# Softmax sums of a cross attention inverted through a 128x32 layout, maxima one step earlier and sent two steps earlier, and side work moved between the steps of a batch

## The chip, the cores and the metric

The kernel runs on one core of one Trainium2 chip. The metric is the device time in microseconds (us) of one execution. Its engines are TensorE (PE, with PEld for its weight loads), VectorE (DVE), ScalarE (ACT), GpSimd (POOL) and SyncE (SP), and 16 DMA engines. ACTq and SPq are the instructions with which ScalarE and SyncE issue DMAs.

## The reference, cut to what matters

A gated cross attention over 16 batch elements, and then six layers of a local transformer:

```python
x = x + tanh(g_xattn) * cross(layernorm(x), ctx, ctx, mask)          # x (16, 256, 128), ctx (16, 1601, 128)
x = x + tanh(g_ffn) * local_transformer(layernorm(x))                 # 6 layers; the change leaves them alone

def cross(q, k, v, mask):                                             # 16 heads of 8
    qh, kh, vh = heads(q @ w_q + b_q), heads(k @ w_k + b_k), heads(v @ w_v + b_v)
    scores = where(mask, -1e9, qh @ kh.T / sqrt(8))                   # (256, 1601) for each head
    return (softmax(scores) @ vh) @ w_o + b_o
```

All of it is computed in 32-bit accuracy; a head is only 8 wide. So the kernel splits each of q and k into three bf16 parts, and one product over 72 rows (9 pairs of parts by 8) gives a head's scores.

## The kernel before, in words

The cross attention is `cross_phase`, some 1,960 of the 5,907 us; the rest is `ffn_phase`, which the change does not touch.

**Batch, turn, step.** `iteration(cur, nxt, prev, base)` works on three batch elements at once: it attends for `cur`, projects and prepares `nxt`, and finishes `prev`. A batch has 4 turns (q = 0 to 3), one for each group of 4 heads, and a turn has 13 steps (kt), one for each tile of 128 keys (the last has 65). The text writes a step as (turn, step), so (1, 12) is the last step of turn 1. The row loop `rows` runs two iterations per pass, with a back edge after it.

**A step on TensorE.** First one or two units of the pass that seeks maxima: scores of 128 queries by 1,024 or 577 keys into `b_s` (line 741), for the heads of a coming turn. Then the scores of this turn's 4 heads, transposed, into `b_e`: the mask through an identity product (line 755) and two products each (line 759), whose operand holds the 72 rows and 3 more, which carry minus the maximum of each query. ScalarE takes the exponential (line 441). Then the values product of the step before, `products` (line 661), into `b_pv`; its ninth column is the softmax sum. Last, if the table `uses` names one for this step, a side product into the bank `b_p`: projections of keys (k), values (v) and queries (q), means and variances of the two layer norms, the maxima's transpose (max), the broadcast of the sums to a head's rows (sums), and the output projection (out). One side product waits for the reader of the one before.

**Maxima.** VectorE takes the row maxima of each unit (line 514). At step TURN (7) of turn q it combines them (line 593), TensorE transposes them (680), VectorE negates (527), GpSimd splits them into three bf16 parts (`max_parts`, lines 362 to 371), and at step 10 ScalarE issues three DMAs that put them into `q_op` (line 485). The first mask product of turn q + 1 waits for their landing (`mrow_in`).

**Sums.** After the last turn VectorE keeps `b_pv` in `u4` (`keep_u`, line 636). In turn 0 of the next iteration the 4 heads' sums are broadcast over 128 rows by two products (716), copied to `ru` (568), inverted by four reciprocals of 128x256 (602), and multiplied into `u4` (608); the output projection reads the result (722).

**Loads.** SP issues all other DMAs in one order: at the end of the last turn `k_op[3]` of the coming batch (9 DMAs of 8 rows, line 264), then the two loads of x, then, once y1 and xn of `prev` are there, their stores (292, 295), then `k_scr` (the key parts to DRAM, 302), from it `k_op[0]` (9 DMAs), `q_scr` (312), from it the query operand `q_op` (9 DMAs, 321), `k_op[1]`, the next contexts (254) and masks (257, 258), and `k_op[2]`. A wait in this order holds all that stands behind it. The heads' maxima units of turn 0 of `nxt` start at (2, TURN) and need `k_op[0]` and `q_op`.

## Time and profile before

| | |
|---|---|
| median of 3 runs | 5908.12 us (5897.64 to 5935.22) |
| the profiled execution | 5908.96 us, span 5907.2 us |
| busy over the span | PE 5563.4 us (94%), DVE 3640.7 (62%), ACT 4018.5 (68%), POOL 2651.1 (45%) |
| mean granted TensorE clock | 0.976 |

In the columns of the profile, a group is one line of the kernel on one engine with its tile; "idle before" is how long the engine had nothing to do ahead of it, and the arrow names what ended that. In a timeline each row begins with its start in us from the span's start and its duration. A busy TensorE is not TensorE at its peak, since the ends of matmuls are modelled.

### The profile page before, as it was taken

The numbers are of one execution on the slowest core, as the hardware profiler recorded it, in microseconds if no ns is written. First come the engines' busy times: TensorE is split into PE (matmuls) and PEld (weight loads), VectorE is DVE, ScalarE is ACT, GpSimd is POOL, SyncE is SP. The second block draws the span as 40 slices with busy tenths as digits, with TensorE's granted clock in tenths as the row PEclk, the third lists the DMA queues.
The fourth block names the chain that finished last, engine by engine and source line by source line (L and its number), as shares of the span: only waits on it lengthen the run. The fifth ranks groups of instructions, "written<-read, shape, count | busy, mean of one in ns | idle before, by whom it ended". The sixth has DMA issues, their size and how long they took to land.

```text
span 5907.2 us, 162346 instructions
## 1 busy us (share of the span) xinstructions
PE 5563.4 (94%) x51848; PEld 3300.2 (56%) x51848; DVE 3640.7 (62%) x8009; ACT 4018.5 (68%) x10790; POOL 2651.1 (45%) x2280
## 2 busy tenths in 40 slices
PE   5999999999999969999999999999999999999997
PEld 2444444444444446666666666666666666666665
DVE  3666666666666546665666666666666566666664
ACT  2555555555544548887888788877888788878886
POOL 2211122111211046665666556655666566656663
PEclk9999999999999989999999999999999999999999
DMA  3343333433334133333333333333333333333332
GB/s 79 64 76 59 63 56 72 76 62 63 56 68 70 28 117 98 100 99 101 100 96 100 97 106 97 96 101 106 97 96 97 107 98 95 96 110 97 96 96 79
DMA packets 146289, 512.26 MB, mean 87 GB/s; under 512 B 31996, under 2 KB 48252, under 8 KB 127404
## 3 DMA queue, kind: packets, MB, share of 16 engines
q1 hardware_dynamic: 144300, 506.02, 32.8%
q8 instruction: 260, 4.26, 0.3%
q14 instruction: 193, 1.58, 0.1%
q10 hardware_dynamic: 1536, 0.40, 0.0%
HBM read 223.41 MB, written 30.68 MB: 43 GB/s over the span
## 4 chain that ended last, share of the span: by engine, by line
PE 44%; ACT 12%; issue 5%; DVE 2%; ACTq 0%; POOL 0%; DMA 0%; SPq 0%; DVEq 0%; POOLq 0%
PE b_qk L1433 9%; PE b_c L1474 6%; PE b_o L1392 5%; PE b_pt L1372 5%; ACT probs L1135 5%; PE b_sc L1360 4%; PE b_nv L1408 3%; PE b_qk L1444 3%; PE b_sc L1351 2%; ACT L1174 2%; ACT L78 2%; PE b_c L1504 2%; PE b_nv L1504 1%; ACT ln_n L1100 1%; PE b_c L1479 1%
## 5 line engine op out<-in xcount | busy, mean ns | idle before, releaser
L441 ACT ACTIVATE eT<-b_e 128x512 f32<-128x512 f32 (+1 forms) x1664 | 907.7, 594 | 966.4 <-PE b_e L759 961.0
L1135 ACT ACTIVATE probs<-b_sc,nb,rq 128x96 f32<-128x96 f32 (+1 forms) x3072 | 1324.7, 449 | 21.0 <-DVE nb L1268 19.8
L514 DVE CUSTOM_DVE_ANT_0 junk<-b_s,mq 128x1024 bf16<-128x1024 f32 (+1 forms) x1024 | 1000.4, 991 | 447.6 <-PE b_s L741 422.2
L1063 POOL TENSOR_TENSOR probs<-probs,rsums 128x512 f32<-128x512 f32 (+1 forms) x768 | 716.7, 933 | 716.2 <-DVE rsums L1204 708.2
L1259 DVE TENSOR_REDUCE b_sc<-b_sc 128x4 f32<-128x512 f32 (+1 forms) x768 | 486.4, 633 | 804.7 <-PE b_sc L1360 804.5
L1122 ACT ACTIVATE probsT<-b_pt 128x512 f32<-128x512 f32 x768 | 456.1, 594 | 564.3 <-PE b_pt L1372 558.8
L1433 PE MATMUL b_qk<-xs,weights 128*128 128x256 f32 x3072 | 751.5, 388 | 71.8 <-POOL xs L1055 40.2
L755 PE MATMUL b_e<-mk,identb 128*128 128x512 bf16 (+1 forms) x1664 | 654.6, 393 | 45.7 <-DMA q_op<-mp 34.1
L759 PE MATMUL b_e<-q_op,k_op 75*128 75x256 bf16 (+1 forms) x3328 | 658.5, 280 | 0.0
L1433 PEld LDWEIGHTS b_qk<-xs,weights 128*128 128x128 f32 x3072 | 561.8, 193 | 162.4 <-ACT sq L1149 49.4
L1135 ACT ACTIVATION_READ_ACCUMULATOR probs<-b_sc,nb,rq 128x1 f32 x3072 | 643.5, 209 | 0.9 <-issue 0.9
L1392 PEld LDWEIGHTS b_o<-probsT,v 128*64 128x64 f32 x9216 | 371.6, 137 | 439.1 <-issue 269.5
L1238 DVE TENSOR_TENSOR rot_s<-b_qk,rot_tab 128x512 f32<-128x512 f32 x768 | 526.4, 685 | 121.2 <-PE b_qk L1433 118.4
L1032 POOL TENSOR_TENSOR kT<-kT,rot_p 128x1024 f32<-128x1024 f32 x192 | 454.8, 2369 | 263.3 <-DMA rot_p<-rot_s 261.3
L741 PE MATMUL b_s<-k_op,q_op 72*128 72x512 bf16 (+1 forms) x2048 | 517.3, 351 | 41.7 <-issue 27.3
L661 PE MATMUL b_pv<-eT,vx 128*9 128x256 f32 x6656 | 532.7, 393 | 4.0 <-ACT eT L441 4.0
L1149 ACT ACTIVATE sq<-b_qk 128x512 f32<-128x512 f32 x768 | 450.1, 599 | 126.6 <-DVE kT L1244 66.3
L1392 PE MATMUL b_o<-probsT,v 128*64 128x64 f32 (+1 forms) x9216 | 517.2, 248 | 15.8 <-ACT probsT L1122 6.8
L1372 PE MATMUL b_pt<-ident,probs 128*128 128x128 f32 x3072 | 506.3, 288 | 0.0
L759 PEld LDWEIGHTS b_e<-q_op,k_op 75*128 75x128 bf16 (+1 forms) x3328 | 339.4, 102 | 271.9 <-issue 33.4
L1040 POOL TENSOR_TENSOR kT<-kT,rkb 128x1024 f32<-128x1024 f32 x192 | 452.0, 2354 | 60.8 <-DMA rkb<-rk_scr 60.8
L1032 POOL TENSOR_TENSOR qT<-qT,rot_p 128x1024 f32<-128x1024 f32 x192 | 453.8, 2363 | 35.4 <-POOL xs L1072 20.9
(133 smaller groups left out, 8343.8 us busy)
## 6 DMA issues: line engine op xcount, KB each, us to landing
rot_p<-rot_s SPq DMA_DIRECT2D x768, 256.0 KB, 2.4
rkb<-rk_scr SPq DMA_DIRECT2D x192, 512.0 KB, 6.2
k_op<-k_scr SPq DMA_DIRECT2D x576, 100.1 KB
v<-v SPq DMA_DIRECT2D x192, 256.0 KB, 3.7
k_scr<-kp SPq DMA_DIRECT2D x48, 400.2 KB, 3.4
ctxT<-in_ctx SPq DMA_DIRECT2D x17, 800.5 KB, 19.9
weights<-in_ffn_w SPq DMA_DIRECT2D x24, 512.0 KB, 5.3
q_op<-q_scr SPq DMA_DIRECT2D x144, 64.0 KB
```

The lines of the kernel that those rows point to most:

```text
L441: nc.scalar.activation(eT[0:n, g % 2, i * 512:(i + 1) * 512], b_e[i][0:n, :], ACT.Exp).then_inc(s["e_ready"], 1)
L514: nc.vector.tensor_tensor_reduce(junk[:, half, 0:n], b_s[u % 2][:, 0:n], mq[:, p, qt, half * 1024:half * 1024 + n], 1.0, LOWEST, ALU.add, ...
L661: last = nc.tensor.matmul(b_pv[32 * h:32 * h + DK + 1, 0:S], vx[0:n, p, kt, 4 * q + h, :], eT[0:n, g % 2, h * S:(h + 1) * S], start=(kt == ...
L755: nc.tensor.matmul(b_e[i][0:n, :], identb[0:n, 0:n], mk[0:n, p, kt, :].unsqueeze(1).to_broadcast([n, 2, S]), start=True, stop=False, skip_ ...
L759: last = nc.tensor.matmul(b_e[i][0:n, j * S:(j + 1) * S], k_op[q][0:MROW + 3, 2 * i + j, kt * P:kt * P + n], q_op[0:MROW + 3, p, 4 * q + 2 ...
L1032: nc.gpsimd.tensor_tensor(dst, dst, rot_p[:, i % 2, :].rearrange("p (j t) -> p j t", j=4), ALU.add).then_inc(s["sum_ready"], 1)
L1063: nc.gpsimd.tensor_tensor(pu, pu, rsums[:, u % 2, :].unsqueeze(2).to_broadcast([P, 4, w]), ALU.mult).then_inc(s["pn_ready"], 1)
L1135: last = nc.scalar.activation(probs[:, t, k % 2, 2 * e + h, c0:P], b_sc[:, 512 * e + h * w:512 * e + (h + 1) * w], ACT.Exp, bias=nb[:, k % ...
L1238: nc.vector.tensor_tensor(per_block(rot_s[:, q % 2, 512 * (i % 2):512 * (i % 2 + 1)]), per_block(src), rot_tab[:, tab + 1, :].unsqueeze(1) ...
L1372: last = nc.tensor.transpose(b_pt[:, i * P:(i + 1) * P], probs[:, t, u % 2, i, :], ident[:, :])
L1392: last = nc.tensor.matmul(b_o[r, o0 + q0:o0 + q1], v[:, p, tile, vc], probsT[:, u % 2, c + q0:c + q1], start=True, stop=True, skip_group_c ...
L1433: last = nc.tensor.matmul(b_qk[:, 512 * (i % 2) + x * S:512 * (i % 2) + (x + 1) * S], weights[:, c0:c0 + P], xs[:, p, :], start=True, stop ...
```

## The change

- `TURN` goes from 7 to 6: the maxima of a turn are combined at step 6, and ScalarE sends them at TURN + 2 = 8 instead of 10.
- The reciprocals leave the broadcast layout. SP now stores the 4 rows of sums of `u4` to DRAM (`sum_scr`), loads them as 128x32 (`r_sum`), VectorE takes one reciprocal of 128x32 at (0, 3) after a wait for that load, SP stores it (`inv_scr`) and loads it back as 4 rows (`r_row`). The broadcast products read `r_row`, at (0, 8) and (0, 9) instead of (0, 1) and (0, 2), and VectorE multiplies them from the bank into `u4`'s copy, in one instruction each.
- The side products stand at other steps: keys at 1 to 4 instead of 3 to 6, out at 11 instead of 8, the mean and variance of y in turn 1 instead of turn 0, q and the values a step later. The first key part is taken at (0, 5) instead of (0, 7), the second at (0, 11) instead of (0, 10), xn is computed at (1, 5) instead of (1, 3). GpSimd takes the maxima of turn 0 ahead of the keys' first difference.
- The last values product of a batch, and the copy of its result, move behind the first scores of the next batch.

```diff
-TURN = 7
+TURN = 6
...
             if prev:
-                at += [(0, 1, "sums", 0), (0, 2, "sums", 1), (0, 8, "out", 0), (0, 10, "mean_y", 0),
-                       (0, 12, "var_y", 0)]
+                at += [(0, 8, "sums", 0), (0, 9, "sums", 1), (0, 11, "out", 0), (1, 0, "mean_y", 0),
+                       (1, 3, "var_y", 0)]
             if nxt:
-                at += [(0, 3, "k", 0), (0, 4, "k", 1), (0, 5, "k", 2), (0, 6, "k", 3), (0, 9, "mean_q", 0),
-                       (0, 11, "var_q", 0), (1, 1, "q", 0), (1, 3, "v", 0), (1, 5, "v", 1), (1, 9, "v", 2),
-                       (1, 11, "v", 3), (3, TURN, "max", 3)]
+                at += [(0, 1, "k", 0), (0, 2, "k", 1), (0, 3, "k", 2), (0, 4, "k", 3), (0, 10, "mean_q", 0),
+                       (0, 12, "var_q", 0), (1, 2, "q", 0), (1, 4, "v", 0), (1, 8, "v", 1), (1, 10, "v", 2),
+                       (1, 12, "v", 3), (3, TURN, "max", 3)]
...
                     sp.dma_start(xb[:, :], ins["xin"][:, b, :]).then_inc(s["xb_in"], 16)
+
+                    sp.wait_ge(start_in, 48)
+                    sp.wait_ge(s["u_kept"], count("u_kept", b, 4))
+                    sp.dma_start(sum_scr, u4[DK:P:32, :, :].rearrange("h q t -> h (q t)")).then_inc(s["sum_out"], 16)
+                    sp.wait_ge(start_in, 48)
+                    sp.wait_ge(s["sum_out"], count("sum_out", b, 16))
+                    sp.dma_start(r_sum[:, :], sum_scr.rearrange("h (x c) -> (h x) c", c=32)).then_inc(s["sum_in"], 16)
+                    sp.wait_ge(start_in, 48)
+                    sp.wait_ge(s["inv_ready"], count("inv_ready", b, 1))
+                    sp.dma_start(inv_scr.rearrange("h (x c) -> (h x) c", c=32), r_inv[:, :]).then_inc(s["inv_out"], 16)
+                    sp.wait_ge(start_in, 48)
+                    sp.wait_ge(s["inv_out"], count("inv_out", b, 16))
+
+                    sp.wait_ge(start_in, 48)
+                    sp.wait_ge(s["un_ready"], count("un_ready", b, 2, back=1))
+                    sp.dma_start(r_row[DK:P:32, :, :].rearrange("h q t -> h (q t)"), inv_scr).then_inc(s["inv_in"], 16)
...
-                        if kt == 10:
+                        if kt == TURN + 2:
...
                     elif kind == "sums":
                         b = prev[0]
-                        dve.wait_ge(s["un_ready"], count("un_ready", b, j + 1, back=1))
-                        nc.vector.tensor_copy(ru[:, 2 * j:2 * j + 2, :], b_p[:, :].rearrange("p (q t) -> p q t", q=2)
-                                              ).then_inc(s["sums_kept"], 1)
+                        dve.wait_ge(s["t1_ready"], count("t1_ready", b, 1, back=1))
+                        nc.vector.tensor_tensor(ru[:, 2 * j:2 * j + 2, :], u4[:, 2 * j:2 * j + 2, :],
+                                                b_p[:, :].rearrange("p (q t) -> p q t", q=2), ALU.mult
+                                                ).then_inc(s["un_ready"], 1)
...
-                        if prev and q == 0 and 3 <= kt <= 6:
+                        if prev and q == 0 and kt == 3:
 
                             b = prev[0]
-                            dve.wait_ge(s["sums_kept"], count("sums_kept", b, 2))
-                            nc.vector.reciprocal(ru[:, kt - 3, :], ru[:, kt - 3, :]).then_inc(s["ru_ready"], 1)
-                        if prev and q == 0 and kt in (5, 7):
-                            j = (kt - 5) // 2
-                            b = prev[0]
-                            dve.wait_ge(s["ru_ready"], count("ru_ready", b, 2 * j + 2))
-
-                            nc.vector.tensor_tensor(ru[:, 2 * j:2 * j + 2, :], u4[:, 2 * j:2 * j + 2, :],
-                                                    ru[:, 2 * j:2 * j + 2, :], ALU.mult).then_inc(s["un_ready"], 1)
+                            dve.wait_ge(s["sum_in"], count("sum_in", b, 16))
+                            dve.wait_ge(s["inv_out"], count("inv_out", b, 16, back=1))
+                            nc.vector.reciprocal(r_inv[:, :], r_sum[:, :]).then_inc(s["inv_ready"], 1)
                         if cur and kt == 0 and q > 0:
                             keep_u(dve, cur, q - 1)
+                        if prev and kt == 0 and q == 0:
+                            keep_u(dve, prev, 3)
...
-                        if prev and at == (1, 3):
+                        if prev and at == (1, 5):
                             b = prev[0]
                             dve.wait_ge(s["lrsy_ready"], count("lrsy_ready", b, 1))
...
-                        pe.wait_ge(s["u_kept"], count("u_kept", b, 4))
-                        last = nc.tensor.matmul(b_p[:, :], w_sb[:, XW_S:XW_S + P], u4[:, 2 * j:2 * j + 2, :],
+                        pe.wait_ge(s["inv_in"], count("inv_in", b, 16))
+                        last = nc.tensor.matmul(b_p[:, :], w_sb[:, XW_S:XW_S + P], r_row[:, 2 * j:2 * j + 2, :],
                                                 start=True, stop=True)
...
                             if g:
-                                products(*divmod(g - 1, KT))
+                                products(cur, *divmod(g - 1, KT))
+                        if prev and (q, kt) == (0, 0):
+                            products(prev, 3, KT - 1)
...
-                if cur:
-                    products(3, KT - 1)
```

VectorE in the loop's first iteration, steps (0, 2) and (0, 3), before: the maxima of one unit each (on `b_s`), the copy of the second half of the sums, and the first reciprocal of 128x256.

```order
L514 ISA junk,smax<-b_s0,mq 128x1024 [waits s_done,s_max]
L514 ISA smax 128x1
...
L567 REGISTER_ALU [waits bank_filled]
L568 COPY ru<-b_p 128x512 [waits un_ready]
L514 ISA junk,smax<-b_s1,mq 128x577 [waits s_done,s_max]
L602 RECIPROCAL ru<-ru 128x256 [waits sums_kept]
L514 ISA junk,smax<-b_s0,mq 128x1024 [waits s_done,s_max]
L602 RECIPROCAL ru<-ru 128x256 [waits sums_kept]
```

VectorE at (0, 3) and behind it with the change: the wait for the load of the sums, the small reciprocal, and then the maxima of steps 4 and 5.

```order
L536 ISA junk,smax<-b_s0,mq 128x1024 [waits s_done,s_max]
L625 ISA [waits sum_in]
L626 RECIPROCAL r_inv<-r_sum 128x32 [waits inv_out]
L536 ISA junk,smax<-b_s1,mq 128x577 [waits s_done,s_max]
L536 ISA junk,smax<-b_s0,mq 128x1024 [waits s_done,s_max]
L536 ISA junk,smax<-b_s1,mq 128x577 [waits s_done,s_max]
L615 ISA [waits s_max]
L616 TENSOR_TENSOR smax1<-smax 128x8 [waits mneg_ready]
```

The four large reciprocals are gone, and the wait for a DMA (`sum_in`) stands ahead of the maxima of steps 4 and 5.

SP from the end of one iteration on, before.

```order
L264 DMA k_op<-k_scr 8x6404 x8
L283 DMA xa<-in_xin 128x256
L289 DMA xb<-in_xin 128x256
L292 DMA x_scr<-y 128x256 [waits y1_ready]
L295 DMA xn_scr<-xn_x 128x256 [waits xn_ready,start_in]
L302 DMA k_scr<-kp 128x1601 [waits klo_ready]
```

SP at the same place with the change.

```order
L269 DMA k_op<-k_scr 8x6404 x8
L288 DMA xa<-in_xin 128x256
L294 DMA xb<-in_xin 128x256
L298 DMA sum_scr<-u 4x1024 [waits u_kept]
L301 DMA r_sum<-sum_scr 128x32 [waits sum_out]
L304 DMA inv_scr<-r_inv 128x32 [waits inv_ready]
L310 DMA r_row<-inv_scr 4x1024 [waits un_ready]
L313 DMA x_scr<-y 128x256 [waits y1_ready,start_in]
L316 DMA xn_scr<-xn_x 128x256 [waits xn_ready,start_in]
L323 DMA k_scr<-kp 128x1601 [waits klo_ready]
```

The four transfers of the sums stand behind the 9 DMAs of `k_op[3]` and the two loads of x, and ahead of the stores of y1 and xn and of `k_scr`.

TensorE across the back edge of the loop with the change: the last scores of a batch, and then the first of the next.

```order
L776 MATMUL b_e1<-q_op,k_op3 65x256 x2
L678 MATMUL b_pv<-eT,vx 9x256 [waits e_ready]
L238 UNCONDITIONAL_BRANCH
L758 MATMUL b_s0<-k_op1,q_op 128x512 [waits s_max]
L771 ISA [waits mrow_in]
L772 MATMUL b_e0<-mk,identb 128x512 [waits e_ready]
L776 MATMUL b_e1<-q_op,k_op0 128x256 x2
L678 MATMUL b_pv<-eT,vx 9x256 [waits e_ready]
```

Before, both values products stood ahead of the branch, one behind the other; now the batch's last one stands behind the next batch's first scores.

## Rows read from the trace of the kernel before

**Rows 1.** Busy time by stretch: window, length, PE, PEld, DVE, ACT, POOL, clock, DMA, GB/s

```profile
223.20:1960.80 1737.60, 1686.26 (x12881) 750.08 (x12880) 1146.10 (x2283) 894.62 (x1624) 330.48 (x364) 0.96 0.36 65
1088.70:1123.20 34.50, 34.12 (x237) 15.96 (x236) 28.02 (x51) 19.66 (x34) 10.09 (x8) 1.00 0.18 35
1123.20:1154.30 31.10, 29.54 (x246) 14.49 (x244) 21.01 (x45) 15.72 (x31) 8.55 (x9) 1.00 0.34 82
1154.30:1184.00 29.70, 28.94 (x217) 11.64 (x218) 16.52 (x34) 14.32 (x26) 2.48 (x5) 0.89 0.72 113
1307.00:1333.50 26.50, 26.21 (x224) 11.08 (x225) 16.08 (x34) 14.10 (x26) 2.49 (x5) 1.00 0.24 37
...
1184.00:1211.60 27.60, 26.28 (x224) 11.04 (x224) 16.61 (x36) 14.10 (x26) 2.49 (x5) 1.00 0.21 38
```

**Rows 2.** Waits in the cross attention: who for whom, us in total, times, longest

```profile
PE b_e L755 <- DMA q_op<-mp: 34.1, 19, 3.6
```

**Rows 3.** Timeline of one batch, ACT and PE: start, us, engine, line, operation

```profile
1147.56 0.59 ACTq L485 DMA_DIRECT2D q_op<-mp  x1
1154.31 0.56 PE L755 MATMUL b_e<-mk,identb 128*128 128x512 bf16 x1 [1.57 <-DMA q_op<-mp]
1178.24 0.61 ACTq L485 DMA_DIRECT2D q_op<-mp  x1
1183.98 0.39 PE L755 MATMUL b_e<-mk,identb 128*128 128x512 bf16 x1 [0.75 <-DMA q_op<-mp]
```

**Rows 4.** DMA queues in 1151.5:1154.5; ScalarE's are in q10

```profile
q10 hardware_dynamic: 24, 0.01, 0.9%
```

**Rows 5.** Timeline of SP in that batch

```profile
1090.95 0.37 SPq L289 DMA_DIRECT2D xb<-in_xin  x1
...
1133.61 0.35 SPq L295 DMA_DIRECT2D xn_scr<-xn_x  x1
...
1139.01 3.00 SPq L264 DMA_DIRECT2D k_op<-k_scr  x9
...
1153.75 3.00 SPq L321 DMA_DIRECT2D q_op<-q_scr  x9
...
1160.12 0.37 SPq L254 DMA_DIRECT2D ctxT<-in_ctx  x1
```

**Rows 6.** DMA issues of that batch: KB each, median us from issue to landing

```profile
ctxT<-in_ctx SPq DMA_DIRECT2D x1, 800.5 KB, 21.2
xb<-in_xin SPq DMA_DIRECT2D x1, 128.0 KB, 8.7
x_scr<-y SPq DMA_DIRECT2D x1, 128.0 KB, 1.8
```

**Rows 7.** Timeline of another batch, the start of its turn 3

```profile
678.62 0.61 ACTq L485 DMA_DIRECT2D q_op<-mp  x1
685.98 0.39 PE L755 MATMUL b_e<-mk,identb 128*128 128x512 bf16 x1 [2.37 <-DMA q_op<-mp]
```

**Rows 8.** Busy time by stretch: that turn 3, and turn 0 of a third batch

```profile
686.00:718.50 32.50, 30.96 (x224) 11.96 (x224) 16.48 (x34) 14.32 (x26) 2.49 (x5) 0.84 0.21 34
966.30:1003.90 37.60, 37.20 (x237) 16.89 (x236) 27.63 (x50) 19.89 (x34) 10.09 (x8) 0.91 0.16 30
```

**Rows 9.** Groups by line and form on DVE: the large reciprocals

```profile
L602 DVE RECIPROCAL ru<-ru 128x256 f32<-128x256 f32 x64 | 111.6, 1747 | 0.0
```

**Rows 10.** Timeline of PE: last values product, a mean's product, the output projection

```profile
1087.89 0.40 PE L661 MATMUL b_pv<-eT,vx 65*9 65x256 f32 x4 [0.26 <-ACT eT L441]
1111.12 1.99 PE L722 MATMUL b_p<-ru,w_sb 128*128 128x256 f32 x8 [0.32 <-DVE mneg L527]
1114.91 0.70 PE L702 MATMUL b_p<-xa,w_sb 128*128 128x256 f32 x2
1115.44 0.42 PE L741 MATMUL b_s<-k_op,q_op 72*128 72x512 bf16 x2
```

**Rows 11.** The page's costliest groups: the maxima

```profile
L514 DVE CUSTOM_DVE_ANT_0 junk<-b_s,mq 128x1024 bf16<-128x1024 f32 (+1 forms) x1024 | 1000.4, 991 | 447.6 <-PE b_s L741 422.2
```

More of the change, by code:

```diff
@@ L69 @@
 X_NVEC = 4
-N_SETX = 2
+N_SETX = 3
 EXP_LN_TABLES = 6
@@ L134, in cross_phase @@
         ru = sb("ru", [P, 4, S])
+        r_sum = sb("r_sum", [P, 32])
+        r_inv = sb("r_inv", [P, 32])
+        r_row = sb("r_row", [P, 4, S])
         t1 = sb("t1", [P, S])
@@ L147, in cross_phase @@
         q_scr = nc.dram_tensor("q_scr", [2, 3, P, S], BF16, kind="Internal").ap()
+        sum_scr = nc.dram_tensor("sum_scr", [4, 4 * S], F32, kind="Internal").ap()
+        inv_scr = nc.dram_tensor("inv_scr", [4, 4 * S], F32, kind="Internal").ap()
         b_s = [ctx.enter_context(nc.psum_tensor(f"b_s{i}", [P, 1024], F32)) for i in range(2)]
@@ L157, in cross_phase @@
                    qf_ready=1, qhi_ready=1, qres_ready=1, qmid_ready=1, qlo_ready=1,
-                   mq_ready=1, mk_ready=1, xq_ready=1, sums_kept=2, ru_ready=4, un_ready=2, t1_ready=1, y1_ready=1,
+                   mq_ready=1, mk_ready=1, xq_ready=1, inv_ready=1, un_ready=2, t1_ready=1, y1_ready=1,
                    xn_ready=1, lcq_ready=1, lsqq_ready=1, lveq_ready=1, llnq_ready=1, lrsq_ready=1,
@@ L166, in cross_phase @@
         dma_per = dict(xa_in=16, xb_in=16, x1_kept=16, xn_kept=16, ctx_in=16, m8_in=16, mt8_in=16, kscr_in=48,
-                       qscr_in=48, qop_in=9 * 16, mrow_in=4 * 48)
+                       qscr_in=48, sum_out=16, sum_in=16, inv_out=16, inv_in=16, qop_in=9 * 16, mrow_in=4 * 48)
         s = {n: sem(n) for n in (*per, *dma_per)}
@@ L184, in last_reader @@
                            q=("qf_ready", 1), mean_q=("lcq_ready", 1), mean_y=("lcy_ready", 1),
-                           var_q=("lveq_ready", 1), var_y=("lvey_ready", 1), sums=("sums_kept", j + 1),
+                           var_q=("lveq_ready", 1), var_y=("lvey_ready", 1), sums=("un_ready", j + 1),
                            out=("t1_ready", 1))[kind]
@@ L355, in _ @@
             nc.gpsimd.memset(vx[:, :, :, :, :], 1.0).then_inc(set_pool, 1)
+            nc.gpsimd.memset(r_row[:, :, :], 0.0).then_inc(set_pool, 1)
             def max_parts(row, j):
@@ L374, in iteration @@
                 for q in range(4):
-                    if nxt and q == 0:
-                        b = nxt[0]
-                        pool.wait_ge(s["khi_ready"], count("khi_ready", b, 1))
-                        nc.gpsimd.tensor_tensor(kf[:, :], kf[:, :], kp[:, 0, :], ALU.subtract
-                                                ).then_inc(s["kres_ready"], 1)
                     if nxt and q == 1:
@@ L390, in iteration @@
                         max_parts(row, q)
+                    if nxt and q == 0:
+                        b = nxt[0]
+                        pool.wait_ge(s["khi_ready"], count("khi_ready", b, 1))
+                        nc.gpsimd.tensor_tensor(kf[:, :], kf[:, :], kp[:, 0, :], ALU.subtract
+                                                ).then_inc(s["kres_ready"], 1)
                     if nxt and q == 0:
@@ L451, in iteration @@
                                                      bias=vec[:, XV_BK:XV_BK + 1]).then_inc(s["kf_ready"], 1)
-                        if nxt and at == (0, 7):
+                        if nxt and at == (0, 5):
                             b = nxt[0]
@@ L456, in iteration @@
                             nc.scalar.activation(kp[:, 0, :], kf[:, :], ACT.Copy).then_inc(s["khi_ready"], 1)
-                        if nxt and at == (0, 10):
+                        if nxt and at == (0, 11):
                             b = nxt[0]
@@ L460, in iteration @@
                             nc.scalar.activation(kp[:, 1, :], kf[:, :], ACT.Copy).then_inc(s["kmid_ready"], 1)
-                        if nxt and at == (1, 2):
+                        if nxt and at == (1, 3):
                             b = nxt[0]
@@ L465, in iteration @@
                             nc.scalar.activation(qp[:, 0, :], qf[:, :], ACT.Copy).then_inc(s["qhi_ready"], 1)
-                        if nxt and at == (1, 4):
+                        if nxt and at == (1, 5):
                             b = nxt[0]
@@ L469, in iteration @@
                             nc.scalar.activation(qp[:, 1, :], qf[:, :], ACT.Copy).then_inc(s["qmid_ready"], 1)
-                        if nxt and at == (0, 12):
+                        if nxt and at == (1, 0):
                             rstd("q", nxt, 0)
-                        if prev and at == (1, 0):
+                        if prev and at == (1, 4):
                             rstd("y", prev, 1)
-                        if kt == 10:
+                        if kt == TURN + 2:
                             item = (cur, q + 1) if q < 3 else (nxt, 0)
@@ L615, in iteration @@
                         at = (q, kt)
-                        if nxt and at == (1, 0):
+                        if nxt and at == (1, 1):
                             b = nxt[0]
@@ L627, in iteration @@
                                                     ).then_inc(s["xn_ready"], 1)
-                if cur:
-                    keep_u(dve, cur, 3)
             def keep_u(dve, row, q):
@@ L648, in iteration, with products @@
                 where = uses(cur, nxt, prev)
-                def products(q, kt):
-                    b, p = cur
+                def products(row, q, kt):
+                    b, p = row
                     n = tile_keys(kt)
@@ L768, in iteration @@
                                 bank(i, kind, j)
-                if cur:
-                    products(3, KT - 1)
             rows(pe, iteration)
```

## The prediction

> **What bounds the kernel now.** I read the page first, then the busy time by stretch for the cross attention, then the waits, and last the timeline of the batch whose turns begin at 1088.7, 1123.2, 1154.3 and 1184.0. The change touches the cross attention alone. Its 14 whole batches take 1737.6 us [rows 1], 124.1 each; TensorE is busy for 97% of that and VectorE for 66%, so TensorE sets the time, and VectorE's work costs something only where TensorE waits for it. The reader should compare turns: turn 3, which has no side products but the maxima's, takes 26.5 us where nothing disturbs it, or 27.6 in every second batch, where the loop's back edge falls; turn 2 has no more work and takes 29.7, at a mean clock of 0.89 [rows 1]. What ended TensorE's wait there is the landing of the maxima: 34.1 us over 19 waits, the longest 3.6 [rows 2]. In this batch they were sent at 1147.56 and TensorE went on at 1154.31, 6.75 us later [rows 3]. All 24 of ScalarE's packets run between 1151.5 and 1154.5 [rows 4], though the last DMA was issued by 1149.4: they stood behind the load of `k_op[0]`, issued from 1139.01 to 1142 [rows 5]. The wait is short, but TensorE's granted clock then falls from 2.4 to 1.2 GHz for a part of the turn. What that costs is seen apart from any wait in a turn 0 that took 37.6 us at a mean of 0.91 against 34.5 at 1.00 [rows 8, 1]: 3.1 us.
>
> **The clean batch of the changed kernel.** Turn 3 without the exposed wait of its last values product (0.3, which is the 0.26 of the row and what follows it [rows 10]) and without that product itself (0.5) is 25.6 us, and so is turn 2. A side product of 256 columns takes 0.53 (1114.91 to 1115.44 [rows 10]). Turn 0 is 34.5, plus 0.5 for the values product that it now gets, less 1.1 for mean and variance of y, less 0.4 for what its output projection waited (0.32 [rows 10]): 33.5. Turn 1 is 31.1 plus 1.1, less the wait of 1.57 [rows 3] with the tenth or two of issue beside it: 30.4. With 0.7 for the back edge, the mean over two batches of 1.1 and a little more where the clock is touched, a batch is 33.5 + 30.4 + 25.6 + 25.6 + 0.7 = 115.8 us. That would be 8.3 less than now. The question is which waits come in its place.
>
> **The removed VectorE work is worth almost nothing.** Four reciprocals of 1747 ns [rows 9] and two copies leave VectorE, but it was idle for more than that; only the 0.4 above was on TensorE's path. The new reciprocal has 32 elements in a row instead of 256: between 32/256 of 1747 ns and all of it [rows 9]; I take 0.3 us, near the share.
>
> **The sums' round trip: a new wait in turn 0.** The store of the sums is issued by SP behind the 9 DMAs of `k_op[3]` and the two loads of x. What that means is seen in those loads: 128 KB landed 8.7 us after issue there, against 1.8 for as much when nothing stood ahead (the store of y1) [rows 6]. The second load of x was issued at 1090.95 [rows 5], so it lands at 1099.65, 10.9 after the batch's first scores; the new first scores come 0.8 earlier against these loads, so 11.7. The sums' store follows by about half a microsecond and their load takes some 2.1 (between the 1.8 above and the 2.4 of `rot_p` on the page): 14.4 in this batch. The page has 9.0 for the median of that landing and other batches have later issues, so up to 17; I take 15.8. VectorE arrives at (0, 3) at about 9 and waits. Behind it in its queue are the maxima of steps 4 and 5. TensorE may run two units ahead, so it stops inside step 5, before its second unit: 5 steps of 1.97 (25.6 / 13) and three and a bit key products of 1.0 are 13.0. It goes on after the landing, the reciprocal (0.3) and one maximum (0.99 [rows 11]): at 17.1. **Wait 4.1 us**, between 3 and 5.3 by the rows; 0 if the landing came by 11.6. The return trip has until step 8 and is hidden. After such a wait the clock falls; price 3.1 as above, up to 4.9 by the turn 3 that took 32.5 where 27.6 is usual [rows 8, 1].
>
> **The maxima of turn 2: the wait goes.** SP's whole chain is moved, because `k_scr` stands behind the store of xn. The latter is issued 10.4 after turn 1's start now (1133.61 against 1123.2 [rows 5]). Two steps later, and with the mean and variance of y ahead of it, it is at 5 x 1.97 + 3 x 0.53 + 1.0 = 12.4 for the steps ahead, 2.0 for the two maxima of its own step and 0.4 for xn: 14.8. Turn 0 is 1.0 shorter, so against the batch's start **every load is 3.4 us later**. `k_op[0]` is issued 50.3 after the start now (1139.01 - 1088.7), then 53.7 plus turn 0's delay; the maxima are sent at 33.5 + 8 x 1.97 + 2.6 + 1.7 = 53.6 plus the same delay. They meet the first pieces of that load instead of nine, and turn 2 needs them only at 63.9. I count the wait as gone. Two steps and a half, 4.9 us, are left between combining the maxima and the send, against three and a half now. No row shows the parts late, so their price lies between nothing and a step; since ScalarE has about a step in hand before the next scores are there, I take nothing.
>
> **The loads of turn 2: a wait in its place.** (2, 6) now needs the query operand, a step earlier. That load's 576 KB, issued from 1153.75 [rows 5], is all in by about 1162 to 1163, which is 73.5 to 74.5; 3.4 later it is 77 to 78, and TensorE is there at 33.5 + 30.4 + 11.8 = 75.7. Wait up to 2.4. Behind it come `k_op[1]`, contexts and masks. The contexts land at 1160.12 + 21.2 = 1181.3 [rows 5, 6], 92.6 from the start; now 96.0. The maxima of turn 3 are sent at 81.4 and needed at 89.5, both with turn 0's delay on top. Sent 8 us before the need, they go into a queue that is still 14 us deep. Where turn 2 ran undisturbed in the trace, this is what happened: sent at 678.62, waited for until 685.98, 7.4 us [rows 7], and the clock fell in the turn that followed [rows 8]. If they wait for the contexts, TensorE loses 96.0 - 89.5 = 6.5; if they pass, only the 2.4 of the query operand. **I take 5.0**, nearer to the upper end, since both waits in rows 3 and that in rows 7 lasted until large transfers issued long before had run, and 3.1 for the clock.
>
> The trace thus shows small transfers of ScalarE's queue held for 5 to 7 us by SP's. The Trainium skill (DMA: Bandwidth & Descriptors, Queues, rings and completion order) says that a DMA engine takes turns between queues, packet by packet. By that rule the maxima would pass at the next packet, which is the second rival; the held packets of rows 4 speak against a quick pass, though not against one behind deeper queues.
>
> **Sum.** 115.8 + 4.1 + 3.1 + 5.0 + 3.1 = 131.1 us a batch against 124.1: 7.0 more, over 14 batches 98 us. The profiled execution took 5908.96, as good as the median of the three runs (5908.12), so about **6007 us**. With the low values (3.0, 2.4, each clock 3.1) a batch is 127.4 and the time 5955; with the high (5.3, 6.5, each clock 4.9) 137.4 and 6095. The likeliest case alone spans 5955 to 6090.
>
> **Rivals.**
> 1. Faster: small transfers are not held by large ones at all. Place: engine queues during `k_op[3]` and during `k_op[1]` with the contexts. The sums land within 11.6 of the batch's start and the maxima pass; then 115.8 + 2.4 = 118.2 a batch, 83 us less: 5826. It decides from the point where the reciprocal no longer starts after TensorE's step 5. For it: in turn 0 the DMA engines are busy for only 0.18 of the time [rows 1]. Against it: 8.7 us for the load of x.
> 2. Same: SP's own queue holds the sums, but ScalarE's maxima pass, and the wait of 2.4 is too short to lower the clock. 115.8 + 7.2 + 2.4 = 125.4, 18 us more: 5927. For it: in turn 2 of the batch above the wait was only 0.75 [rows 3].
> 3. Same: the maxima's parts are late at step 8, so the send is no earlier than now and the old wait stays, while the rest cancels. About 5908. Against it: in turn 0 of the change GpSimd takes them ahead of its large subtraction.
>
> **Chances.** Likeliest case 0.55, rival 1 0.2, rival 2 0.18, rival 3 0.07. A measurement of this kernel tells about 1% (59 us) from no change. The likeliest case holds a tenth below 5967. So slower 0.5, same 0.28, faster 0.22. The range that leaves out 2 in 10 goes from the fast rival to the high end: 5820 to 6080.
>
> **What would show it.** In turn 0: VectorE idle ahead of the reciprocal of 128x32 for some 6 us, ended by a DMA, and TensorE idle ahead of a maxima unit in step 5. At the start of turn 2 no wait for `q_op<-mp`, at the start of turn 3 one of several us. The granted clock below 1 in turns 0 and 3 rather than in turn 2. I am wrong if `r_sum` lands within 11.6 us of the batch's first scores, or if turn 3 starts without a wait.

## The result: 1.15% slower, and the profile after

| | before | changed |
|---|---|---|
| median | 5914.75 us (5897.64 to 5935.22, 4 runs) | 5989.22 us (5983.71 to 5996.13, 4 runs) |
| ratio | | 1.0115, 95% interval [1.0096, 1.0133] |
| the profiled execution | 5908.96, span 5907.2 | 5983.71, span 5981.9 |

The changed kernel is slower. Its line 3 of the page shows that VectorE has less to do than before (3640.7 us there), as the change wants, and that TensorE has not:

```profile
PE 5581.8 (93%) x51848; PEld 3303.4 (55%) x51848; DVE 3555.3 (59%) x7929; ACT 4014.9 (67%) x10790; POOL 2648.7 (44%) x2281
```

The busy time by stretch, with the columns of [rows 1]: first the 14 whole batches, then the four turns of the eighth of them, and last a turn 0 without a wait (that of the batch before it).

```profile
221.10:2017.70 1796.60, 1692.99 (x12882) 748.45 (x12881) 1074.51 (x2212) 895.20 (x1624) 327.80 (x364) 0.96 0.34 64
1121.60:1164.70 43.10, 38.09 (x241) 16.35 (x240) 20.63 (x40) 19.66 (x32) 8.44 (x7) 0.88 0.19 30
1164.70:1195.50 30.80, 30.60 (x249) 15.23 (x248) 22.50 (x49) 16.14 (x32) 10.01 (x10) 1.00 0.31 79
1195.50:1228.20 32.70, 29.01 (x217) 11.66 (x216) 16.84 (x36) 14.32 (x26) 2.48 (x5) 0.90 0.68 107
1228.20:1256.50 28.30, 25.90 (x217) 10.88 (x218) 16.73 (x35) 14.10 (x26) 2.49 (x5) 1.00 0.25 42
1000.20:1033.70 33.50, 33.50 (x241) 15.40 (x241) 20.69 (x40) 19.21 (x32) 8.42 (x7) 1.00 0.15 33
```

A batch takes 1796.6 / 14 = 128.3 us where it took 124.1. That is 59 of the 75 us by which the span grew. The last batch is 7 longer (VectorE waits 8.5 us for the sums there, and TensorE 7.2 behind it), the first 2 shorter. The phase behind the cross attention, which the change leaves alone, is 11 longer, and was 2 to 13 longer in all ten experiments below, so that the one profiled execution of before may have been a good one there; why stays open. By turns, the mean over the 14 batches (times read from the first scores of each turn):

| | turn 0 | turn 1 | turn 2 | turn 3 | batch |
|---|---|---|---|---|---|
| before | 35.2 | 31.2 | 29.8 | 28.0 | 124.1 |
| changed | 38.2 | 30.8 | 31.6 | 27.7 | 128.3 |
| predicted for the changed | 33.5 + 7.2 | 30.4 | 25.6 | 25.6 + 8.1 | 131.1 (0.7 for the back edge) |

The waits of those batches (engine and line, what was waited for: total us, times, longest) name both places at which time is lost:

```profile
DVE r_inv L626 <- DMA r_sum<-sum_scr: 55.7, 11, 7.4
PE b_s L758 <- DMA q_op<-q_scr: 48.5, 14, 4.9
PE b_s L758 <- DVE smax L536: 32.9, 24, 5.0
PE b_e L772 <- DMA q_op<-mp: 6.5, 6, 1.5
```

**Turn 0.** In the timeline of the batch that begins at 1121.6, the store of the sums is issued by SP behind `k_op[3]` and both loads of x, and the load back can be issued only 11.25 us later (5.4 to 11.5 in all but the last time). The reciprocal itself takes 0.35 us, and TensorE goes on a microsecond later:

```profile
1120.74 3.38 SPq L269 DMA_DIRECT2D k_op<-k_scr  x9
1125.47 0.54 SPq L298 DMA_DIRECT2D sum_scr<-u  x1
1136.72 0.33 SPq L301 DMA_DIRECT2D r_sum<-sum_scr  x1
1138.54 0.35 DVE L626 RECIPROCAL r_inv<-r_sum 128x32 f32<-128x32 f32 x1 [7.42 <-DMA r_sum<-sum_scr]
1139.65 0.61 PE L758 MATMUL b_s<-k_op,q_op 72*128 72x512 bf16 x1 [5.01 <-DVE smax L536]
```

The brackets hold how long the engine was idle ahead of an instruction, and what ended that. The load, alone in the queues by then, lands 1.8 us after issue, as the store of y1 does [rows 6]. It is thus the store that is held. The price of the wait is more than 5.0 us, since after it the granted clock is 1.2 GHz for most of the next 10 us:

```profile
1139.60:1150.00 10.40, 10.35 (x51) 3.65 (x52) 4.39 (x10) 5.01 (x7) 1.83 (x4) 0.54 0.03 6
1150.00:1164.70 14.70, 14.70 (x100) 7.30 (x99) 9.60 (x16) 6.84 (x11) 6.61 (x4) 1.00 0.01 2
```

**Turns 2 and 3.** Rows of SP, ScalarE and TensorE in the same batch. The query operand's DMAs were issued at 1199.96, 78.3 us after the batch's start, against 65.0 in [rows 5]; TensorE waits for them at (2, 6), and its clock is low behind that wait. The maxima of turn 3 are sent at 1219.32 behind `k_op[1]` and the contexts:

```profile
1199.96 2.98 SPq L342 DMA_DIRECT2D q_op<-q_scr  x9
1206.40 0.37 SPq L259 DMA_DIRECT2D ctxT<-in_ctx  x1
1210.66 1.03 PE L758 MATMUL b_s<-k_op,q_op 72*128 72x512 bf16 x2 [3.55 <-DMA q_op<-q_scr]
1219.32 0.61 ACTq L507 DMA_DIRECT2D q_op<-mp  x1
```

```profile
1210.70:1228.20 17.50, 17.36 (x118) 6.75 (x119) 8.32 (x17) 7.81 (x14) 2.48 (x5) 0.81 0.78 127
```

The contexts land 20.1 us after issue, at 1226.5 (DMA issues of the batch: KB, median us to landing), and 16 of ScalarE's 24 packets, in q10, run from 1226.0 to 1228.3, next to 136 of SP's:

```profile
ctxT<-in_ctx SPq DMA_DIRECT2D x1, 800.5 KB, 20.1
```

```profile
q1 hardware_dynamic: 136, 0.46, 55.5%
q10 hardware_dynamic: 16, 0.00, 1.0%
```

So the maxima are held by some 7 us, but turn 3 begins only at 1228.2 and needs them only then. Nothing waits here, nor in 7 more of the 14 batches; in the other 6 TensorE waits 0.3 to 1.5 us.

### The profile page after: what moved, and what is told of

The parts are those of the page before. It is cut to its first block, busy times and chain, and to the rows that moved or that the text cites. A ratio compares the mean times of both kernels' runs of the same rounds, so it can differ in the third digit from the quotient of the medians.

```text
span 5981.9 us, 162395 instructions
## 1 busy us (share of the span) xinstructions
PE 5581.8 (93%) x51848; PEld 3303.4 (55%) x51848; DVE 3555.3 (59%) x7929; ACT 4014.9 (67%) x10790; POOL 2648.7 (44%) x2281
## 4 chain that ended last, share of the span: by engine, by line
PE 44%; ACT 11%; issue 5%; DVE 2%; POOL 0%; ACTq 0%; DMA 0%; SPq 0%; DVEq 0%; POOLq 0%
PE b_qk L1450 9%; PE b_c L1491 6%; PE b_o L1409 5%; PE b_pt L1389 5%; ACT probs L1152 4%; PE b_sc L1377 4%; PE b_nv L1425 3%; PE b_qk L1461 3%; PE b_sc L1368 2%; ACT L1191 2%; ACT L78 2%; PE b_c L1521 2%; PE b_nv L1521 1%; PE b_c L1496 1%; ACT ln_n L1117 1%
## 5 line engine op out<-in xcount | busy, mean ns | idle before, releaser
L384 POOL CAST mp<-mneg 4x256 bf16<-4x256 f32 x64 | 24.9, 388 | 1392.6 <-DVE mneg L549 1392.6
```

## Experiments

Two theories of the mechanism were at stake. **A**: SP's large transfers hold what is issued behind them, in SP's own queue (the sums) and in ScalarE's (the maxima), and the store of xn in front of `k_scr` keeps the whole chain of loads late. **B**: time is lost in the compute queues, by where the change puts maxima, reciprocals and side products. Every kernel is shown with its ratio to the kernel before.

### The sums ahead of `k_op[3]`

The changed kernel; the 9 DMAs of `k_op[3]` are issued behind the four transfers of the sums.

```diff
                     sp.dma_start(r_row[DK:P:32, :, :].rearrange("h q t -> h (q t)"), inv_scr).then_inc(s["inv_in"], 16)
+                if cur:
+                    b, p = cur
+                    sp.wait_ge(start_in, 48)
+                    sp.wait_ge(s["e_done"], count("e_done", b, 8 * KT, back=1))
+                    load_k(b, p, 3)
...
-                    for q in (2, 3):
+                    load_k(b, p, 2)
```

> The changed kernel, with one thing moved: SP issues the 9 DMAs of k_op[3] behind the four transfers of the sums instead of ahead of them. Theory (the sums are held by that load): the store of the sums and its load back then take what they take in the last iteration, where nothing is ahead, 2.05 us to the next issue and 1.8 to land; the sums are there at about 8 us from the batch's first scores, VectorE does not wait at (0, 3), turn 0 falls from a mean of 38.2 us to about 34, and the kernel takes 5989 - 15 x 4.2 = about 5926. Rival (the round trip is slow by itself, four transfers one behind the other): VectorE still waits at (0, 3), no change, 5989.

Measured: 5931.36 us (5918.39 to 5945.05), ratio 1.0024 [1.0007, 1.004]. The timeline of SP shows 1.9 us from the store's issue to that of the load, in place of 11.25:

```profile
1092.95 0.54 SPq L298 DMA_DIRECT2D sum_scr<-u  x1
1094.82 0.33 SPq L301 DMA_DIRECT2D r_sum<-sum_scr  x1
```

VectorE no longer waits for `r_sum`, and turn 0 falls from 38.2 to 34.7; turn 2 stays at 31.5, with 47.3 us of waits for the query operand. The edit also lets the two loads of x go out earlier, since they no longer stand behind `k_op[3]`. So the place of the sums in SP's queue cost 58 us of the whole, and the round trip by itself costs nothing in the whole batches: turn 0 is the clean 33.5 in 9 of the 14, and longer only in five that follow a back edge.

### The stores of y1 and xn behind `q_scr`

The changed kernel; SP issues the two stores not ahead of `k_scr`, but behind `q_scr`.

```diff
-                    sp.wait_ge(s["y1_ready"], count("y1_ready", b, 1))
-                    sp.dma_start(x1_scr[:, b, :], y1[:, :]).then_inc(s["x1_kept"], 16)
...
-                    sp.wait_ge(s["xn_ready"], count("xn_ready", b, 1))
-                    sp.dma_start(xn_scr[:, b, :], xn[:, :]).then_inc(s["xn_kept"], 16)
...
                         sp.dma_start(q_scr[p, c], qp[:, c, :]).then_inc(s["qscr_in"], 16)
+                if prev:
+                    b = prev[0]
...
+                    sp.wait_ge(s["y1_ready"], count("y1_ready", b, 1))
+                    sp.dma_start(x1_scr[:, b, :], y1[:, :]).then_inc(s["x1_kept"], 16)
...
+                    sp.wait_ge(s["xn_ready"], count("xn_ready", b, 1))
+                    sp.dma_start(xn_scr[:, b, :], xn[:, :]).then_inc(s["xn_kept"], 16)
```

> The changed kernel, with one thing moved: SP stores y1 and xn behind the issue of q_scr, so that k_scr and k_op[0] wait only for the key parts. Theory (turn 2 waits because the whole chain of loads stands behind the store of xn): k_scr is issued some 10 us earlier, the wait for the query operand in step 6 of turn 2 (3.5 us a batch in the changed kernel) and the waits for the maxima at turn 3 go, turn 2 falls from a mean of 31.6 us to 26 to 27, the kernel takes about 5989 - 14 x 5 = 5919. Rival (the loads are bound by the DMA engines, not by when they begin): the wait in turn 2 shrinks by less than 1 us, 5975 to 5989. Turn 0 stays at 38 by both.

Measured: 5903.74 us (5891.68 to 5911.18), ratio 0.9978 [0.9964, 0.9991]. Turn 2 falls from 31.6 to 26.0 and turn 3 from 27.7 to 27.0; no wait for the query operand or for maxima is left. The sums' wait stays (48.6 us over the batches, turn 0 38.4). The late chain of loads cost 85 us, more than the 70 expected.

### Both

> Both moves of SP's order together. If the three waits of the changed kernel have these two causes, a batch takes close to the clean 115.8 us of the prediction, 116 to 118, and the kernel 5989 - 14 x 11 = about 5835, below the kernel before. If the granted clock falls all the same, or new waits take their place, 5870 or more.

Measured: 5847.93 us (5843.69 to 5850.17), ratio **0.9877 [0.986, 0.9895]**: the two moves together beat both kernels. Turns 34.9, 30.8, 26.0, 27.0; a batch is 118.7, a little above the 116 to 118 expected, as the time is above 5835, and 141 of 5989 us are gone, about what the two gave apart (58 + 85). The undisturbed batch is 33.5 + 30.8 + 26.0 + 26.1 = 116.4, by the medians of the turns.

### Only the earlier maxima, on the kernel before

```diff
-TURN = 7
+TURN = 6
...
-                        if kt == 10:
+                        if kt == TURN + 2:
```

> The kernel before with TURN = 6 and the maxima sent at step 8, nothing else of the change. Theory (held transfers are hidden when sent 8 us ahead): the wait at the start of turn 2 and the low clock behind it go, turn 2 needs no query operand late (its load lands at about 74.5 us from the batch's start, step 6 of turn 2 comes at 75.7), turn 3 waits 0 to 2 us; a batch takes 118 to 121 instead of 124.1, the kernel 5830 to 5880. Rival (the wait only moves from turn 2 to turn 3, as in the batch of the prediction's rows 7): within 0.5% of 5909.

Measured: 6022.04 us (6020.1 to 6025.76), ratio 1.0171 [1.0153, 1.019]. Neither expectation holds. Turn 2 gains (29.8 to 28.0), but turn 0 takes 43.5 us where it took 35.2. The timeline of its turn 0 shows why: GpSimd waits for the keys' first part and takes their large subtraction, 3.23 us, and only then the maxima's five small steps; ScalarE's queue stands at step 8 until these are done, and ScalarE is idle for 7.72 us ahead of the exponential behind the DMAs. TensorE waits 4.1 to 4.3 us for that exponential in each of the 14 batches (the last row is of the waits).

```profile
1170.27 3.23 POOL L378 TENSOR_TENSOR kf<-kf,kp 128x1601 f32<-128x1601 f32 x1 [32.17 <-ACT kp L456]
1173.44 0.59 POOL L362 CAST mp<-mneg 4x256 bf16<-4x256 f32 x1
1176.45 0.39 POOL L371 CAST mp<-mres 4x256 bf16<-4x256 f32 x1 [0.17 <-POOL mres L368]
1176.87 1.82 ACTq L485 DMA_DIRECT2D q_op<-mp  x3
1178.88 1.08 ACT L441 ACTIVATE eT<-b_e 128x512 f32<-128x512 f32 x2 [7.72 <-issue]
PE b_e L755 <- ACT eT L441: 64.3, 42, 4.3
```

### The same, with GpSimd's order of the change

```diff
-                    if nxt and q == 0:
-                        b = nxt[0]
-                        pool.wait_ge(s["khi_ready"], count("khi_ready", b, 1))
-                        nc.gpsimd.tensor_tensor(kf[:, :], kf[:, :], kp[:, 0, :], ALU.subtract
...
                         max_parts(row, q)
+                    if nxt and q == 0:
+                        b = nxt[0]
+                        pool.wait_ge(s["khi_ready"], count("khi_ready", b, 1))
+                        nc.gpsimd.tensor_tensor(kf[:, :], kf[:, :], kp[:, 0, :], ALU.subtract
...
```

> The kernel before, with the maxima combined at step 6 and sent at step 8, and with GpSimd taking the maxima of turn 0 ahead of the keys' large subtraction. If that order in GpSimd's queue is what made the same kernel without it lose time in turn 0 (43.5 us there, 35.2 before), turn 0 goes back to 35 or less, turn 2 stays at 28.0, and a batch is about 35.2 + 30.8 + 28.0 + 27.7 = 121.7 us against 124.1: 5875 us, between 5860 and 5900. Rival: the loss is in the step itself (two maxima units, the combination and the transpose too close together at step 6); then turn 0 stays above 41 and the time is about 6000.

Measured: 5967.78 us (5948.18 to 5978.38), ratio 1.01 [1.0072, 1.0128]. Turn 0 is 39.1: the order explains 4.4 of the 8.3 us, and neither figure expected holds. What is left has two candidates in the timeline. The first is a reciprocal of 128x256 between the maxima's transpose and their negation, by which the parts begin late and ScalarE stands 3.54 us:

```profile
1128.02 1.75 DVE L602 RECIPROCAL ru<-ru 128x256 f32<-128x256 f32 x1
1129.68 0.35 DVE L527 TENSOR_SCALAR mneg<-b_p 4x256 f32<-4x256 f32 x1
1135.73 1.08 ACT L441 ACTIVATE eT<-b_e 128x512 f32<-128x512 f32 x2 [3.54 <-PE b_pv L661]
```

But TensorE does not wait for that exponential; its waits for ScalarE are 0.4 us at most. It waits 1.6 to 1.7 us in turn 0 of every batch for VectorE's maxima, and these stand behind `y`. The addition `y` runs beside GpSimd's subtraction, which this edit has moved to that place, and takes 2.90 us:

```profile
1133.65 3.21 POOL L389 TENSOR_TENSOR kf<-kf,kp 128x1601 f32<-128x1601 f32 x1
1134.25 2.90 DVE L582 TENSOR_TENSOR y<-t,xb 128x256 f32<-128x256 f32 x1 [0.20 <-DVE t L573]
1137.07 0.75 DVE L514 CUSTOM_DVE_ANT_0 junk<-b_s,mq 128x577 bf16<-128x577 f32 x1
1137.89 0.42 PE L741 MATMUL b_s<-k_op,q_op 72*128 72x512 bf16 x2 [1.68 <-DVE smax L514]
```

The same addition in the kernel before and in this one (shortest, median and longest in ns):

```profile
L582 DVE TENSOR_TENSOR y<-t,xb x16: 424/456/554, 248.4 to 2084.8; 128x256 f32<-128x256 f32 x16
L582 DVE TENSOR_TENSOR y<-t,xb x16: 424/2724/2901, 249.5 to 2121.1; 128x256 f32<-128x256 f32 x16
```

So theory B has a part in it, though not in the changed kernel: in GpSimd's queue when the subtraction stands ahead of the maxima, and on VectorE when it stands behind them and beside `y`. Where turn 0 is shortest it is 36.9 against 34.5, and 1.7 of these 2.4 us is that wait. This is read from the timeline; neither the overlap nor the reciprocal was taken away by itself.

### Only the stores behind `q_scr`, on the kernel before

The same edit as above, and nothing of the change.

> The kernel before, with nothing but SP's stores of y1 and xn moved behind the issue of q_scr. If the wait of turn 2 in the kernel before comes from k_op[0] being issued only 50 us after the batch's start, behind the store of xn, it goes here: k_scr is stored some 10 us earlier, k_op[0] has landed when the maxima are sent at 59, and turn 2 falls from 29.8 to about 27. What speaks against all of it is that q_op's 9 DMAs may now be issued where k_op[0]'s were. I expect 5875 us, between 5850 and 5900. Rival: the maxima meet q_op's pieces instead, the wait stays, and so does the time, 5910.

Measured: **5827.76 us** (5823.48 to 5829.51), ratio **0.9856 [0.9832, 0.9881]**, below the expected range, with none of the change's parts. The busy time by stretch: the 14 batches, then the turns 0 to 3 of one.

```profile
223.80:1873.40 1649.60, 1626.71 (x12882) 738.44 (x12881) 1145.18 (x2283) 890.94 (x1624) 330.51 (x364) 0.99 0.36 69
1051.10:1085.70 34.60, 34.22 (x239) 16.05 (x238) 28.11 (x51) 19.75 (x34) 10.17 (x8) 1.00 0.21 37
1085.70:1115.00 29.30, 29.30 (x247) 14.45 (x246) 20.15 (x43) 15.62 (x31) 8.47 (x9) 1.00 0.48 105
1115.00:1140.60 25.60, 25.60 (x218) 10.97 (x217) 16.74 (x35) 14.08 (x27) 2.48 (x5) 1.00 0.59 103
1140.60:1168.50 27.90, 26.37 (x226) 11.06 (x224) 17.16 (x36) 14.13 (x27) 2.49 (x5) 1.00 0.27 44
```

A batch is 117.8 us. Against [rows 1] turn 2 falls from 29.7 at 0.89 to 25.6 at 1.00. `k_scr` is stored 33.3 us after the batch's start and not 45.4; `k_op[0]` is issued at 38.0 in place of 50.3, so that the maxima, sent at 59, are no longer held:

```profile
1084.46 1.33 SPq L296 DMA_DIRECT2D k_scr<-kp  x3
1089.13 3.07 SPq L264 DMA_DIRECT2D k_op<-k_scr  x9
1109.98 0.59 ACTq L489 DMA_DIRECT2D q_op<-mp  x1
```

and the wait of [rows 2], 34.1 us in 19, has become

```profile
PE b_e L759 <- DMA q_op<-mp: 5.7, 4, 2.6
```

### That, with the earlier maxima and GpSimd's order

> Both of the last two together: the kernel before, with maxima at step 6 and sent at step 8, GpSimd's order, and SP's stores behind q_scr; four reciprocals of 128x256, no round trip of the sums, side products where they were. If the sums' inversion through 128x32 and the spread of the side products bring nothing by themselves, this is as fast as the changed kernel with both of SP's moves (5848): 34.5 + 30.8 + 26.5 + 27.0 = 118.8 us a batch, 5835 to 5865. If the reciprocals on VectorE do matter at TURN = 6, turn 0 stays at 36 or more and the time is 5880 or above.

Measured: 5885.36 us (5861.24 to 5902.37), ratio 0.9945 [0.9919, 0.9971]. The first expectation falls, and turn 0 and the time are as the second says: turn 0 is 38.8, the other turns are within 0.4 us of the run before (29.7, 26.0, 27.5). The cause that it names, the large reciprocals, isn't shown by that: TensorE again waits 1.6 to 1.7 us in every turn 0 for the maxima behind `y`, which takes 2.7 to 2.9 us beside GpSimd's subtraction, and not over 0.4 us for ScalarE. Maxima at step 6 with GpSimd's order cost 58 us here and bring nothing. Which part of the change makes them free there, the small reciprocal or the later place of the output projection and `y`, was not tested.

### The changed kernel with the maxima at steps 7 and 10 again

`TURN = 7` and `kt == TURN + 3`.

> The changed kernel with the maxima combined at step 7 and sent at step 10 again. The query operand is needed a step (about 2 us) later, so the wait for it goes (its waits were 0.3 us a batch on average up to 3.5); but the maxima of turn 1 are then sent at about 59 us of the batch, into k_op[0]'s pieces, issued from 58 on with the sums' delay. If what holds small transfers is SP's large ones ahead of them, turn 2 now waits at its start again, 2 us or more, and turn 2 stays at 30 to 32: 5960 to 6000 us, with turn 0 as in the changed kernel, 38. Rival: the query operand was all of turn 2's excess; then turn 2 is about 27.5 and the time is about 5930.

Measured: 6017.28 us (6003.59 to 6029.86), ratio 1.0185 [1.0154, 1.0215], a little above the range, with the mechanism as expected: no wait for the query operand is left, but TensorE waits for the maxima in its place, up to 5.0 us at once. The turns are 38.3, 34.9, 30.4 and 26.6, with that wait at the end of turn 1. In the batch from 1132.2 they were sent at 1198.21, behind `k_op[0]`, and gone on with 10.3 us later:

```profile
1193.19 2.99 SPq L269 DMA_DIRECT2D k_op<-k_scr  x9
1198.21 1.81 ACTq L507 DMA_DIRECT2D q_op<-mp  x3
1208.52 0.61 PE L772 MATMUL b_e<-mk,identb 128*128 128x512 bf16 x1 [4.14 <-DMA q_op<-mp]
```

So the earlier maxima are worth some 28 us in the changed kernel.

### The values product alone, on the fastest

The kernel with 5827.76 us, and the last values product with the copy of its result in the next batch's turn 0, as in the change.

> The kernel before with SP's stores behind q_scr (5828 us), and of the change nothing but the last values product and the copy of its result behind the first scores of the next batch. The prediction's clean turns give the move 0.3 to 0.9 us in turn 3 and take 0.5 back in turn 0, so a batch gains 0 to 0.4: 5822 to 5828. What could make it slower: the sums' broadcast stands at (0, 1) here and needs that copy, which is now behind the maxima of (0, 0) on VectorE; if TensorE waits for it, turn 0 is 1 us longer or more and the time 5840 or above.

Measured: 5824.58 us (5818.14 to 5830.72), ratio 0.9857 [0.9835, 0.9878]. No difference to the kernel without the move that could be told. The undisturbed turn 3 is 25.6 in place of 26.5, turn 0 35.1 in place of 34.5.

### Both of SP's moves, with the maxima at steps 7 and 10

> The changed kernel with both of SP's moves (5848 us with the maxima at steps 6 and 8), and the maxima at steps 7 and 10 again. If the earlier maxima only matter where SP's large transfers of k_op[0] stand in their way, they are worth nothing here, since these land by 48 us of the batch and the maxima are sent at 59: 5840 to 5860. Rival: maxima at steps 6 and 8 are worth something by themselves (they were worth 34 us in the changed kernel as it is); then this is 5870 or more.

Measured: 5841.11 us (5837.26 to 5850.35), ratio 0.9883 [0.9863, 0.9903], against 0.9877 at steps 6 and 8: no difference. The earlier maxima matter only while SP's large transfers are in their way. By the medians, this kernel and the changed one with both moves stay 13 to 20 us behind the kernel before with one, though the intervals of the ratios overlap (from 0.9863 and 0.986 on, against up to 0.9881). The traces of the two kernels with 5848 and 5828 us place the difference: 12 us in the whole batches (118.7 against 117.8, by turn 1, 30.8 against 29.8) and 7 in the last batch. There VectorE stands 10.8 us ahead of a maxima unit for nothing that the trace names, and TensorE 7.4 us behind it.

## The prediction, step by step

It said 6007 us, slower, for two waits in queues; 5989 was measured. That the two are so near is luck in part: the 14 batches grew by 59 us and not by 98, and 16 of the 75 us came from the first and last batch and the phase behind, for which the prediction had nothing.

- **What bounds the kernel before** held: turn 2's excess is the maxima held by the large transfers issued ahead of them, and the low clock behind that wait. Issuing those earlier by a single move gave 85 us (ratio 0.9856). That move shifts both `k_op[0]` and `q_scr`, so which of the two held the maxima isn't separated.
- **"8.3 less"** stood against a disturbed batch. By the prediction's own turns the clean batch of the change is 33.5 + 30.4 + 25.6 + 25.6 = 115.1 without the back edge; that of the kernel before, the medians of the turns in the run with the single move, is 34.53 + 29.34 + 25.62 + 26.48 = 116.0. So all parts of the change together had 0.9 us a batch to win over a clean kernel before, and measured they lose 0.4 (116.4 with both moves).
- **The clean turns** were 33.5 (as said), 30.8 (30.4 said), 26.0 and 26.1 (25.6 each said, and 25.6 each measured with the maxima at steps 7 and 10: the earlier send costs 0.4 to 0.5 a turn).
- **VectorE's work is worth almost nothing**: the new reciprocal took 0.35 us (0.3 said). No run changes the reciprocals alone, so their worth is not measured. What VectorE's queue can cost was seen at another place: `y` of 2.7 to 2.9 us beside GpSimd's subtraction, with 1.7 us of wait on TensorE. In the changed kernel `y` takes 2.47 us, beside another large operation of GpSimd (3.02 us), and costs at most 0.2: in the runs in which the sums are not waited for, TensorE waits no longer than that for the maxima.
- **The sums' round trip**, wait 4.1 and clock 3.1 in every batch: the place, the mechanism and the queue were as said, and this step was mis-sized. Turn 0 had a mean of 38.2 with the wait and 34.7 without it (`k_op[3]` behind the sums), so it cost 3.5 and not 7.2; TensorE's waits for the maxima were 32.9 / 14 = 2.4 in the mean. VectorE found the sums there in 3 of 14 batches, and where it waited only 1.53 us (the reciprocal at 1011.26), turn 0 took the clean 33.5.
- **Turn 2's old wait goes**: it did. Turn 1 ends without any wait, and the load chain was later by 4.0 (3.4 said) in a batch with almost no wait in turn 0 (`k_scr` at 49.4 after the start, 45.4 before).
- **The query operand**, "up to 2.4": 48.5 / 14 = 3.5 a batch, with the low clock behind it. Mis-sized.
- **Turn 3's maxima wait for the contexts**, 5.0 and a clock of 3.1: this is the step that failed. The wait was 0.5 us a batch (6.5 in 6), and 8 of 14 turns 3 began without one, which the prediction had named as a sign of being wrong. In the batch shown the clock was low in turn 2 (0.90) and full in turn 3 (1.00), the other way round than it said. The maxima were held as said, until the contexts had run. But the need was worked out as if turn 2 had lost nothing. The wait for the query operand and the low clock behind it had already moved it by 6.0 us (31.6 - 25.6); of the 6.5 that the prediction had as the upper end this leaves 0.5. Two waits behind one queue's work are not added: the first pays for the second. The sum for turns 2 and 3 came out alike all the same: they were given 25.6 + 25.6 + 8.1 = 59.3, and took 31.6 + 27.7 = 59.3 (with the back edge in the measured one only). That is chance in part, since the clock's price was put at the wrong wait.
- **Rival 3**, the maxima's parts late at step 8, did not come true in the change. The run with the earlier maxima alone showed that it is real without GpSimd's order: 6022 us, with TensorE waiting 4.1 to 4.3 us a batch. "Nothing" for that term was right only together with the other edits.
- **Rival 1** (small transfers not held) falls with the move of `k_op[3]`. **Rival 2** had ScalarE's maxima pass SP's transfers and the short wait leave the clock alone. The maxima did not pass, and the wait for the query operand did lower the clock.

## What to carry to other kernels

Before costing a change, work out the clean time of the kernel before as well as of the new one: if they are alike, everything that the change may bring is the removal of a wait, and the cheapest way to remove that wait is to look for what stands in front of it. Here two stores of 128 KB, which nothing reads soon, kept an in-order DMA queue waiting for a late result; six lines moved were worth 1.4%, where the change, with edits to all five engines, lost 1.15%.

When a stage gets a new dependent round trip through DRAM, ask what bytes are issued ahead of it: from the store's issue to the load's landing it took 3.7 us (1.9 + 1.8) with nothing ahead, and up to 13 behind nine loads of 100 KB and two of 128 KB. And when two waits drain the same queue, take the later end once. Last, before a late engine is blamed, look at what TensorE itself waits for: ScalarE stood 3.54 us in one run and cost TensorE nothing that its rows show, while a short addition beside a large operation of GpSimd did.

## What the runs showed of the hardware

- Transfers of 2 KB in ScalarE's queue were held by SP's large ones issued ahead of them: sent at 1219.32 in the changed kernel, 16 of the 24 packets ran only from 1226.0 on; with the maxima sent at step 10 it was 10.3 us from send to use. Sent at 1109.98 in the kernel before with the stores moved, they had all run 3.0 us later.
- A wait of TensorE of 5.0 us was followed by 10.4 us at a mean granted clock of 0.54, one of 3.55 us by 17.5 us at 0.81. By an estimate from these figures both cost about as much again as the wait: 10.4 x 0.46 = 4.8 and 17.5 x 0.19 = 3.3 us.
- VectorE's addition `y` of 128x256 took 0.42 to 0.55 us in the kernel before. It took 2.7 to 2.9 us in 14 of 16 batches when it began during GpSimd's subtraction of 128x1601 (3.21 us), and 0.42 in the last two of the same run, where GpSimd has none. In the changed kernel it took 2.47 beside another operation of GpSimd (3.02 us). Each long one ended 0.28 us behind GpSimd's, as if VectorE were held until GpSimd is done.
- In the fastest kernels a stretch at 1.2 GHz is left in turn 0 of some batches behind the loop's back edge (4 of 7 in the kernel before with the stores moved), where TensorE stood 1.0 to 1.6 us for nothing that the trace names. It costs 1.5 to 3 us (turns 0 of 36.0 and 37.7 against 34.5). In the kernel before with the stores moved, the beginning of such a turn 0, by stretch:

```profile
1168.50:1178.50 10.00, 10.00 (x46) 4.00 (x45) 4.51 (x9) 3.47 (x6) 0.00 (x0) 0.66 0.48 97
1178.50:1188.50 10.00, 10.00 (x64) 4.21 (x63) 9.23 (x12) 5.32 (x9) 0.00 (x0) 1.00 0.01 2
```

Why it is long in one batch and short in another stays open.
